# A mixture-of-experts layer on one core: fixed first tiles for every expert, two of them fetched by one-hot matmuls ahead of the routing

**Profile.** How to read it: one execution, slowest core, us unless ns; L and a number is a source line. 1 busy time by engine, 2 the same in 40 slices (tenths; PEclk the granted TensorE clock), 3 DMA queues, 4 the chain that set the end, 5 groups by cost and what they waited for, 6 DMA issues and landing times.

```text
span 110.9 us, 2701 instructions
## 1 busy us (share of the span) xinstructions
PE 102.0 (92%) x882; PEld 89.9 (81%) x882; DVE 92.2 (83%) x304; ACT 60.6 (55%) x165; POOL 63.5 (57%) x78
## 2 busy tenths in 40 slices
PE   6949998996979999999999999999999999999870
PEld 2427837972347999999999999999999999989760
DVE  5699995668999789999999999899999999779380
ACT  0529536488424866666666666666666666540811
POOL 7872200344018777877777777877877777730000
PEclk9999999999999999999999999999999999999998
DMA  2999999960500121111111221121113331110834
GB/s 71 275 363 420 416 420 418 417 268 5 201 6 25 53 50 52 31 49 52 49 49 55 49 47 50 56 46 38 39 49 53 53 49 47 47 55 29 269 129 142
DMA packets 6992, 13.84 MB, mean 125 GB/s; under 512 B 1137, under 2 KB 4338, under 8 KB 6978
## 3 DMA queue, kind: packets, MB, share of 16 engines
q1 hardware_dynamic: 4016, 9.50, 22.6%
q0 software_dynamic: 1440, 3.04, 11.0%
q10 hardware_dynamic: 1522, 1.12, 3.3%
HBM read 11.08 MB, written 2.59 MB: 123 GB/s over the span
## 4 chain that ended last, share of the span: by engine, by line
PE 64%; DVE 13%; DMA 11%; issue 4%; POOL 3%; ACT 2%; SPq 0%; ACTq 0%; POOLq 0%; DVEq 0%
PE ps L995 17%; PE ps L999 17%; PE ps L1012 15%; DMA cc<-results_dram 5%; DMA results_dram<-y,dst_i 4%; PE ps L921 4%; DMA xs<-x 3%; PE ps L982 2%; PE ps L974 2%; PE ps L870 2%; POOL results_dram L364 2%; PE ps L935 2%; PE ps L967 1%; DVE stats L565 1%; POOL rstd L333 1%
## 5 line engine op out<-in xcount | busy, mean ns | idle before, releaser
L472 ACT ACTIVATE act<-ps,ws 128x128 f32<-128x128 f32 x92 | 33.8, 368 | 23.1 <-PE ps L995 19.6
L819 DVE SCALAR_TENSOR_TENSOR hT<-ps,ws,act 128x128 f32<-128x128 f32 x92 | 31.7, 350 | 6.3 <-ACT act L472 0.9
L995 PE MATMUL ps<-xT,ws 128*128 128x128 f32 x184 | 35.7, 276 | 0.2 <-ACT xT L453 0.2
L999 PE MATMUL ps<-xT,ws 128*128 128x128 f32 x184 | 35.6, 275 | 0.0
L359 POOL DMA_INDIRECT xg<-tokens_dram,src_i x22 | 24.9, 1132 | 12.7 <-DVE src_i L748 6.3
L995 PEld LDWEIGHTS ps<-xT,ws 128*128 128x128 f32 x184 | 27.9, 192 | 0.7 <-issue 0.6
L364 POOL DMA_INDIRECT results_dram<-y,dst_i x21 | 24.7, 1175 | 6.4 <-issue 4.6
L999 PEld LDWEIGHTS ps<-xT,ws 128*128 128x128 f32 x184 | 27.9, 192 | 0.0
L1012 PE MATMUL ps<-ws,hT 128*128 128x128 f32 x184 | 24.4, 276 | 0.2 <-DVE y L778 0.2
L754 DVE COPY ws<-w_all 128x1672 f32 x22 | 22.7, 1037 | 0.0
L1012 PEld LDWEIGHTS ps<-ws,hT 128*128 128x128 f32 x184 | 22.4, 192 | 0.3 <-DVE y L778 0.3
(11 more groups left out here) (159 smaller groups left out, 109.3 us busy)
## 6 DMA issues: line engine op xcount, KB each, us to landing
w_all<-wpack SPq DMA_DIRECT2D x8, 836.0 KB, 13.2
tokens_dram<-xn SPq DMA_DIRECT2D x2, 272.0 KB, 2.2
cc<-ctxn SPq DMA_DIRECT2D x2, 256.0 KB, 5.4
cc<-ctxT SPq DMA_DIRECT2D x1, 512.0 KB, 6.3
cc<-results_dram SPq DMA_DIRECT2D x2, 256.0 KB, 4.6
cc<-results_dram ACTq DMA_DIRECT2D x2, 256.0 KB, 4.9
xg<-tokens_dram,src_i POOLq DMA_INDIRECT x22, 3.1
results_dram<-y,dst_i POOLq DMA_INDIRECT x21, 2.6
```

The costliest lines, as they stand in the source:

```text
L472: sc.activation(act[:, t % 2, c, :], gate_of(FC * t + c), ACT.Gelu, bias=ws[:, t % SLOTS, 2 * F + c:2 * F + c + 1]).then_inc(act_done, 1)
L819: v.scalar_tensor_tensor(out=hT[:, t % 2, c, :], in0=up_of(FC * t + c), scalar=ws[:, t % SLOTS, 2 * F + FC + c:2 * F + FC + c + 1], in1=ac ...
L995: pe.matmul(gate_of(k), ws[:, w, c * P:(c + 1) * P], xT[:, q, :], start=True, stop=True).then_inc(gate_ps, 1)
L999: pe.matmul(up_of(k), ws[:, w, F + c * P:F + (c + 1) * P], xT[:, q, :], start=True, stop=True).then_inc(up_ps, 1)
```

**Timings so far.**

| what | value |
|---|---|
| median of 3 runs (lowest to highest) | 112.9 us (112.37 to 112.98) |
| the profiled execution's own time | 112.71 us |
| its span | 110.9 us |
| PE busy | 102.0 us (92%) |
| DVE (VectorE) busy | 92.2 us (83%) |
| ACT (ScalarE) busy | 60.6 us (55%) |
| POOL (GpSimd) busy | 63.5 us (57%) |
| granted TensorE clock, mean | 0.996 |

**Computes.**

```python
x = x + xattn(layernorm(x), ctx, ctx, ...)        # (8, 128, 128)
xn = layernorm(x)
probs = softmax(einsum('bsd,ed->bse', xn, router_w))
token_probs, probs_idx = top_k(probs, 2)          # gates: zero but for 2 of 8 experts
for e in range(8):                                # F = 512
    y = gelu(xn @ wg[e].T + wg_b[e])
    h = y * (xn @ w1[e].T + w1_b[e])
    out += (h @ w2[e].T + w2_b[e]) * gates[..., e]
x = x + out
```

**Patch.** Tiles 0 to 7 are now the first tiles of experts 0 to 7, whatever the counts; the other 15 tiles follow in the order of the experts. Tiles 0 to 7 use their weights in place. Tiles 0 and 1 are built by one-hots from the placing counts (`picked`), with eight one-hot writes each on VectorE; the routing stands behind the first set, and its inverse matmuls stand inside tile 0's up projection. The remaining 21 tiles are gathered into 8 row buffers, 8 gathers and both clears ahead of the first scatter. The warm-up matmuls of that stretch are cut from 16 to 4. Ahead of that, the copy of the context with a column of ones is gone (the sums come from matmuls of one column), and two small factors move from VectorE to ScalarE.

```diff
-XG = 4
+XG = 8
+PICKED = 2
+REST = T - E
+        def weights(t):
+            return w_all[:, t, :] if t < E else ws[:, t % SLOTS, :]
...
# GpSimd
-            for t in range(1, XG + 1):
+            for t in range(PICKED, XG + PICKED):
                 gather(t)
-            for t in range(1, SENT + 2):
-                if t + XG < T:
-                    gather(t + XG)
-                elif t + XG < T + LATE:
-                    clear(t + XG - T)
-                if t == 2:
-                    pool.wait_ge(dst_done, 1)
-                if t >= 2:
-                    scatter(t - 2)
+            pool.wait_ge(dst_done, 1)
+            for j in range(LATE):
+                clear(j)
+            for t in range(SENT):
+                scatter(t)
+                if t + XG + PICKED < T:
+                    gather(t + XG + PICKED)
...
# ScalarE
-            sc.copy(ws[:, 0, 0:UP], w_all[:, e, 0:UP]).then_inc(staged_up, 1)
-            sc.copy(ws[:, 0, UP:W3], w_all[:, e, UP:W3]).then_inc(staged_down, 1)
             transposed(0)
...
-                    if t <= 1 and c == 2:
+                    if (t, c) in ((0, 3), (1, 2), (2, 1)):
                         transposed(t + 1)
...
# VectorE, first 10 us
-                v.tensor_copy(c33[:, gs, :, 0:HD], cn[:, gs, :].rearrange("p b (h j) -> p b h j", h=H)).then_inc(c33_done, 1)
...
# VectorE, routing
+            def picks(e):
+                for b in range(B):
+                    v.tensor_scalar(pick[:, e, b], lane_one[:, 0], lane_first[:, e, b:b + 1], None,
+                                    ALU.is_equal).then_inc(pick_done, 1)
+
             v.wait_ge(place_ps, 1)
+            v.wait_ge(chosen_done, GN)
+            v.scalar_tensor_tensor(out=lane_first[:].rearrange("p e b -> p b e"), in0=PLACE[:, 0:B, 0:PICKED], scalar=1.0,
+                                   in1=chosen[:, 0:B, 0:PICKED], op0=ALU.add, op1=ALU.mult).then_inc(lane_first_done, 1)
...
+            v.wait_ge(lane_first_done, 1)
+            picks(0)
...
+            d = mark(v.scalar_tensor_tensor(out=beyond[:], in0=digit[:], scalar=-1.0, in1=ranks_of, op0=ALU.add, op1=ALU.add))
...
+            d = mark(v.scalar_tensor_tensor(out=beyond[:], in0=digit[:], scalar=0.0, in1=beyond[:], op0=ALU.is_gt, op1=ALU.mult))
             after(k)
-            k = mark(v.tensor_tensor(tile_of[:], tile_of[:], start[:], ALU.add))
+            k = mark(v.scalar_tensor_tensor(out=start[:], in0=digit[:], scalar=0.0, in1=start[:], op0=ALU.is_gt, op1=ALU.mult))
+            after(d)
+            d = mark(v.tensor_tensor(beyond[:], beyond[:], ranks_of, ALU.subtract))
+            after(d)
+            k = mark(v.tensor_tensor(tile_of[:], beyond[:], start[:], ALU.add))
...
# VectorE, tiles (sources() is the old code from inv_ps to src_done)
                 for c in range(FC):
+                    if t == 0 and c == 1:
+                        picks(1)
+                        sources()
...
-                if 1 <= t < T - 2:
-                    if t >= 2:
-                        v.wait_ge(y_done, t - 1)
+                if E <= t + 2 < T:
+                    v.wait_ge(y_done, t - 1)
                     stage(t + 2, es[t + 2])
                 if t == 0:
                     targets()
+                if t == 2:
+                    later_experts()
...
# TensorE
-            warm(13, 5)
...
+            def picked(e):
+                pe.wait_ge(xT_done, e)
+                for b in range(B):
+                    pe.wait_ge(pick_done, B * e + b + 1)
+                    mm = pe.matmul(pX, xn2[:, b, 0:D], pick[:, e, b, :], start=(b == 0), stop=(b == B - 1))
+                mm.then_inc(xT_ps, 1)
...
# inside up(t), chunk c; inverse() holds the 16 matmuls of INV
+                    if t == 0 and c == 3:
+                        inverse()
...
-                    if t <= 1 and c == 2:
+                    if (t, c) in ((1, 2), (2, 1)):
                         tokens_in(t + 1)
...
-            for t in range(T):
+            pe.wait_ge(xn2_done, B)
+            warm(2, 5)
+            picked(0)
+            warm(2, 5)
+            up(0)
+            picked(1)
+            down(0)
+            up(1)
+            for t in range(2, T):
                 up(t)
-                if 2 <= t < T - 2:
+                if t < T - 2:
                     tokens_in(t + 2)
-                if t >= 1:
-                    down(t - 1)
-                if t == 1:
-                    tokens_in(3)
+                down(t - 1)
```

More of the change, by code:

```diff
@@ L82, in program @@
         tile_edge = sb("tile_edge", [P, B])
-        tile_no = sb("tile_no", [P, T])
+        tile_no = sb("tile_no", [P, REST])
         tile_rep = sb("tile_rep", [P, T, K * B], F16)
@@ L133, in program @@
         key = sb("key", [P, B, E])
-        kmax = sb("kmax", [P, B])
+        kmax = sb("kmax", [P, K, B])
         psum_e = sb("psum_e", [P, B])
@@ L149, in program @@
         past = sb("past", [P, E])
-        cmp_t = sb("cmp_t", [P, T, E])
-        expert = sb("expert", [P, T])
-        expert_i = sb("expert_i", [P, T + 1], I32)
+        cmp_t = sb("cmp_t", [P, REST, E])
+        expert = sb("expert", [P, REST])
+        expert_i = sb("expert_i", [P, REST + 1], I32)
         in_tile = sb("in_tile", [P, T, K * B], F16)
@@ L155, in program @@
         lane_one = sb("lane_one", [P, 2, P], F16)
[L156 to L160, removed]
+        lane_first = sb("lane_first", [P, PICKED, B])
+        pick = sb("pick", [P, PICKED, B, P])
+        beyond = sb("beyond", [P, K * B], F16)
+        digit = sb("digit", [P, K * B], F16)
         lane_lhs = sb("lane_lhs", [P, K * B // LG, P, LG], F16)
@@ L199, in program @@
         LOGIT = [ps[:, 6, g * GB * E:(g + 1) * GB * E].rearrange("p (b e) -> p b e", e=E) for g in range(GN)]
-        PLACE = ps[:, 4, 0:(B + 1) * E].rearrange("p (b e) -> p b e", e=E)
-        INV = ps[:, 7, 0:T]
+        PLACE = ps[:, 7, 0:(B + 1) * E].rearrange("p (b e) -> p b e", e=E)
+        INV = ps[:, 7, (B + 1) * E:(B + 1) * E + T]
         def gate_of(k):
@@ L224, in program @@
         xn_dve = sem("xn_dve"); xn_act = sem("xn_act")
-        g_ps = sem("g_ps"); qsum_done = sem("qsum_done"); bias_done = sem("bias_done"); c33_done = sem("c33_done")
+        g_ps = sem("g_ps"); qsum_done = sem("qsum_done"); bias_done = sem("bias_done");
         s_done = sem("s_done"); exp_done = sem("exp_done"); attn_done = sem("attn_done")
@@ L232, in program @@
         chosen_done = sem("chosen_done"); place_ps = sem("place_ps"); experts_done = sem("experts_done")
-        pick_done = sem("pick_done"); first_expert = sem("first_expert")
+        pick_done = sem("pick_done"); lane_first_done = sem("lane_first_done")
         lane_done = sem("lane_done"); in_tile_done = sem("in_tile_done")
@@ L316, in _ @@
                                pattern=[[1, E], [-1, E]], channel_multiplier=0).then_inc(consts, 1)
-            count(tile_edge[:], [[P, B]])
-            count(tile_no[:], [[1, T]])
-            count(tile_rep[:], [[1, T], [0, K * B]])
+            count(tile_edge[:], [[P, B]], base=P)
+            count(tile_no[:], [[1, REST]])
+            count(tile_rep[:], [[1, T], [0, K * B]], base=-E)
             count(lane_rep[:], [[1, P], [0, LG]])
@@ L355, in gather @@
             def gather(t):
-                q, n = (t - 1) % XG, (t - 1) // XG
+                q, n = (t - PICKED) % XG, (t - PICKED) // XG
                 if n >= 1:
@@ L407, in _ @@
                                   scale=rstd[:, b:b + 1]).then_inc(xn_act, 1)
+                if g == 0:
+                    sc.wait_ge(small_in, 16)
+                    sc.mul(bq_sum[:], col[:, 2:4], float(P)).then_inc(factors, 1)
                 context_sums(g)
+            sc.mul(wp2[:], col[:, 4:5], 2.0).then_inc(factors, 1)
             sc.wait_ge(cT_in, 16)
@@ L456, in _ @@
                 sc.wait_ge(w_in[e], 16)
-            sc.wait_ge(first_expert, 1)
-            e = nc.values_load(expert_0[0:1, 0:1], engines=(sc.engine,), min_val=0, max_val=E - 1,
-                               skip_runtime_bounds_check_because="a count of at most E - 1, as some expert has tokens")
-            sc.copy(ws[:, 0, 0:UP], w_all[:, e, 0:UP]).then_inc(staged_up, 1)
-            sc.copy(ws[:, 0, UP:W3], w_all[:, e, UP:W3]).then_inc(staged_down, 1)
             transposed(0)
             for t in range(T):
[L464 to L467, removed]
+                if t >= E:
+                    sc.wait_ge(staged, t - E + 1)
                 if t >= 2:
@@ L472, in _ @@
                     sc.activation(act[:, t % 2, c, :], gate_of(FC * t + c), ACT.Gelu,
-                                  bias=ws[:, t % SLOTS, 2 * F + c:2 * F + c + 1]).then_inc(act_done, 1)
-                    if t <= 1 and c == 2:
+                                  bias=weights(t)[:, 2 * F + c:2 * F + c + 1]).then_inc(act_done, 1)
+                    if (t, c) in ((0, 3), (1, 2), (2, 1)):
                         transposed(t + 1)
-                if t == 1:
-                    transposed(3)
```

(126 more changed lines are left out.)

17 lines of the change are left out of this document (2 added, 15 removed).

**Outcome.** New time over old: 0.9889, so faster.

The changed kernel takes 111.47 us (median of 5 runs, 111.1 to 111.68), the kernel before 112.78 us beside it (112.37 to 112.98). The ratio is 0.9889, 95% interval 0.9858 to 0.992. Executions more than 1.5% above the fastest of their kernel, nearly all of them at a lower granted TensorE clock, are left out of every ratio.

A forecast was written before the change was run, and what follows sets the result against it. The prediction took VectorE's routing arithmetic as the bound where the change acts, with TensorE busy behind 40.4. Sum: 112.9 less 0.5 (end) and 0.2 (first 10 us), with 0.1 us lost in the middle, 112.3 us; range 110.8 to 113.8.

The forecast's parts named there:

- the 0.5 us booked at the end: End of kernel: GpSimd no longer runs back to back, so the last scatter issues at its result, 0.5 us before 97.19.
- Tile 0 near 30.3: Start of the tiles: eight smaller one-hot writes, 0.15 to 0.2 us each, let tile 0 start near 30.3, 5 us earlier.
- The middle, between tile 0 and tile 1's down projection: Tile 1's down projection, before 42.38 to 43.44, ends between 42.4 and 44.3: on average nothing gained, at best 1.0 us.
- First down projection at 36.7 to 37.5, sources at 35.5 to 36.1, gathers every 1.25 us: After routing: down projection starts before 39.5, sources come 3 to 3.6 us later, tile 4's rows land at 42 to 43.3.
- The edits of the first 10 us worth 0.2 us: First 10 us: the copies and small operations removed there are worth 0.2 us.
- The way to slower (y buffers held, clock lowered): Eight gathers and two clears before the first scatter delay tile 4's result 1 us; fewer warm-ups and idle lower clock: 114.0 us.

**Why the prediction was right, and which step failed.**

The forecast was 112.3 us, 0.6 us under before, in a range of 110.8 to 113.8. Direction and range held; the measured 111.47 us is a gain of 1.3 us, and most of it came from something that the sum did not have. That the total came this near is in part luck: the 0.5 us booked at the end had a wrong reason, the real effect there was worth 1.6 us, and 0.7 us were lost again in the output stores, which the sum did not have either.

**The main cause.** Before, a fetch of TensorE's code met the last scatter of results. It held one of that scatter's packets back by about 1.1 us, to 99.95. The reload began 4.0 us after the scatter's issue, and the last copy of the sums waited for it, to 108.26 us. The change adds instructions to TensorE's program, the fetches fall at other times (92.9 and 105.9 us), the reload begins 2.26 us after the issue, and the copy comes at 106.35. Three kernels bear it out.

- Before's kernel with 64 tiny matmuls in TensorE's program, in place of six wide warm-up ones, took 111.17 to 111.86 us at full clock (before: 112.86 us).
- Before's kernel with the edits of the first 10 us alone, which also add 32 matmul calls, took 111.07 us; its fetch lay at 93.1 us.
- The changed kernel with 80 tiny matmuls in place of six wide ones had the fetch on the scatter again, and its reload began 4.34 us after the scatter. It took 112.88 to 113.94 us at full clock, but about 1 us of that loss at most comes from the end; it also stood idle for 2.32 us near its start.

From the start of TensorE's last down projection to the last copy it took 8.87 and 8.90 us in the two traces where fetch and scatter meet, and 7.23 to 7.50 us in the seven others.

In the changed kernel the next fetch, at 105.9 us, starts just ahead of the output stores' packets. The stores from ScalarE's queue land in a median of 2.6 us (3.1 us with the clears put back late), and in 1.8 to 2.0 us in the seven kernels where no fetch is there. That the fetch holds them back is argued from these traces. If so, the change moved the meeting from a dear place to a cheaper one.

The Trainium skill, "Runtime: NRT & Kernel Launch", section "Instruction fetch mechanics", says that each engine streams its code in blocks of 16 KiB, 256 instructions, on a DMA queue of its own, at a cost that is mostly hidden. The trace agrees on the size (0.02 MB a fetch); in before the cost was hidden from TensorE, but not from the scatter. "DMA: Bandwidth & Descriptors", section "Queues, rings and completion order", says that one DMA engine takes its queues in turn and changes only between packets, and that would let the scatter's packet wait out the fetch. The trace agrees in both meetings seen: the lone packet moves when the fetch ends.

**Tile 0 near 30.3.** Right: 30.39. The eight one-hot writes were put at 0.15 to 0.2 us each and took 1.66 us, 0.21 each.

**The middle, between tile 0 and tile 1's down projection, worth nothing on average (0.1 us lost in the sum).** Right, with 0.16 us lost. Between tile 0's first matmul and tile 1's down projection TensorE has 11.71 us (30.39 to 42.10) where it had 6.96 (35.42 to 42.38). The 4.75 us more are the inverse matmuls (1.36), the second set of one-hot matmuls (1.95), and waits for VectorE's routing (0.33), for the scatter targets (0.55) and for the first gather (0.28), which make 4.47 together. VectorE runs in order, so the work taken from in front of tile 0 came back behind it. The one-hots for tile 1 also replace a transpose of 0.27 us by 1.95 us of matmuls. Before's kernel with the old tiles and only the edits of the first 10 us started TensorE's last down projection within 0.03 us of the whole change (99.13 and 99.10).

**First down projection at 36.7 to 37.5, sources at 35.5 to 36.1, gathers every 1.25 us.** It started at 36.51, the sources were ready at 35.37, and gathers were issued every 1.25 us. One wait of 0.28 us for rows was seen, at tile 2; tile 4's rows were there in time.

**The edits of the first 10 us worth 0.2 us.** Too small at first, near in the end: the placing matmul moved from 27.21 to 26.77, 0.44 us. In the kernel with these edits alone 0.26 us of it was left at the last down projection (99.39 to 99.13).

**0.5 us at the end, because GpSimd no longer runs back to back.** This step failed. The last scatter was issued 0.55 us earlier, as said, but that is not what paid. With the two clears (GpSimd's scatters of zeros) put back late in the changed kernel, so that the scatter again followed a clear at once, the kernel took 111.87 us, TensorE did not wait, and the last copy came at 106.28 us. With the two clears moved early in before's kernel it took 114.11 us. What paid was the end of the meeting of fetch and scatter, 1.6 us between the last down projection and the last copy. What was overlooked stood in the trace of before: the scatter at 97.19 was followed by the reload only at 101.20, against a median of 2.6 us from a scatter's issue to its landing. That excess of over 1 us asked for a look at the DMA queues.

**The way to slower (y buffers held, clock lowered).** Neither came. The first scatter was issued at 48.51, TensorE had no wait from 44 to 92 us, and the granted clock stayed at 1.00, full speed, with only 4 warm-up matmuls in that stretch.

**Open.** The position of the fetch was read in profiled executions only; how often the two meet in the others is inferred from their times. The first edits alone (111.07 us) lie 0.4 us below the whole change (111.47 us). The intervals of the two ratios overlap (0.9767 to 0.9887 and 0.9858 to 0.992), but the traces show a difference of that kind: 2.2 us from the issue of the last output store to the end of the span with the first edits alone, 2.9 us with the whole change. No run moved that second fetch alone.

**What to carry to other kernels.**

When a DMA that ends a phase takes over a microsecond longer than its siblings, look in the DMA view for an instruction packet beside it before explaining it by the program's order; a few instructions added far away then move the time as much as a rewrite. Test a gain of 1% against a kernel that has only the change in code length. And before work is moved behind a stage, add up the in-order queue of the engine that does it: here 5.0 us of an earlier start became 0.16 us of loss, as the same VectorE work and 1.95 us of new matmuls stood one tile later.

**What the runs showed of the hardware that was not expected.**

- A fetch of TensorE's code, 0.02 MB, held one DMA engine for 0.9 to 1.4 us near the end of these kernels. Where it met the last indirect scatter, the reload that waits for that scatter began 4.01 and 4.34 us after its issue, against 2.25 to 2.66 us in the seven other traces.
- In the changed kernel with 80 tiny matmuls more, TensorE stood idle for 2.32 us in the middle of small matmuls, waiting for no engine, with a code fetch begun just before (at about 9.8 us) and all DMA engines busy with loads. From 12.4 to 16.4 us the granted clock was 0.56 to 0.58 of full speed.
- GpSimd's queue was as full as TensorE's: a scatter and a gather every 2.79 us. Two more issues at the start of the tiles delayed TensorE's last down projection by 2.8 us with 4 row buffers (102.22 against 99.39), while in the kernel with 8 buffers it starts at 99.10 or 99.03 with the same two clears at either place.
- With six wide warm-up matmuls replaced by 64 one-column ones, the page of the profiled execution has a granted clock of 0.5 of full speed, the 1.2 GHz level, in two slices of 2.8 us (8.5 to 14.1 us), and of 0.7 and 0.6 in two more (33.8 to 39.4 us), although TensorE was busy throughout 8 to 20 us. Before the first fall TensorE had run eight wide matmuls, the tiny ones for 1.75 us, two wide ones and eight of the context's sums, and had then waited 0.79 us for VectorE. Three of seven executions, at a mean clock of 0.955, took 114.46 to 114.95 us against 111.17 to 111.86 at full clock.
